# Building a routing matrix from pairs of tokens: one zero-padded matmul of 64 columns, or two row tiles of 32 columns

### What is the reference?

```python
sim = jnp.einsum('pbnhd,hkpd->pbnhk', q, keys)
s, i = jax.lax.top_k(sim, k)                     # k = 8, for each of two halves
all_scores = (sx[..., :, None] + sy[..., None, :]).reshape(b, n, h, k * k)
all_idx = (ix[..., :, None] * nk + iy[..., None, :]).reshape(b, n, h, k * k)   # nk = 64
scores, pk = jax.lax.top_k(all_scores, k)
idx = jnp.take_along_axis(all_idx, pk, axis=-1)
w_down, w_up = key_in[idx], key_out[idx]
o = jnp.einsum('bnd,bnhkd->bnhk', inputs, w_down)
o = jax.nn.gelu(o, approximate=False) * jax.nn.softmax(scores, axis=-1)
return jnp.einsum('bnhk,bnhkd->bnd', o, w_up)
```

### Which lines change?

The two tokens of a pair are no longer kept apart by zero columns. Each takes one half of TensorE's rows: a matmul of 64 partitions and 32 columns with the upper 64 rows of `left` and `right`, and one with the lower 64, each writing a PSUM bank of its own. A pair and part thus takes two matmuls where it took one. `right` has 32 columns in place of 64, so three of the four passes are half as long. The build is done in four pieces per tile (NB = 4, in odd groups, 16 pairs each) in place of eight, and ScalarE evicts both banks of a piece (128 x 1024) in one instruction. The mask `upper` needs one half only.

```diff
-    MQ = P // 2 // NG
+    NB = 4
+    MQ = P // 2 // NB
...
-            upper = b.sb("upper", [P, 2, HK], F16)
+            upper = b.sb("upper", [P, HK], F16)
...
-            right = b.sb("right", [P, 2, 2, HM, 2 * NJ], F16)
+            right = b.sb("right", [P, 2, 2, HM, NJ], F16)
...
-                        h = q // (NG // 2)
+                        h = q // (NB // 2)
                         pe.wait_ge(factors_ready, 2 * u + h + 1)
-                        wait_count(pe, A_ready, NG * u + q - 1)
+                        wait_count(pe, A_ready, NB * u + q)
                         for n in range(MQ):
                             m = (q * MQ + n) % HM
                             for part in range(2):
-                                mm = pe.matmul(psA[:, q % 2, n * 2 * NJ:(n + 1) * 2 * NJ], left[:, h, m, :],
-                                               right[:, h, part, m, :], start=(part == 0), stop=(part == 1))
+                                for s in range(2):
+                                    rows = slice(64 * s, 64 * s + 64)
+                                    mm = pe.matmul(psA[:, s, n * NJ:(n + 1) * NJ], left[rows, h, m, :],
+                                                   right[rows, h, part, m, :], start=(part == 0), stop=(part == 1))
                         mm.then_inc(built, 1)
...
-                            if has(t + 1):
-                                build(t + 1, g)
+                            if g % 2 == 1 and has(t + 1):
+                                build(t + 1, g // 2)
...
-                            if has(t + 1):
-                                act.wait_ge(built, NG * (t + 1) + g + 1)
+                            if g % 2 == 1 and has(t + 1):
+                                q = g // 2
+                                act.wait_ge(built, NB * (t + 1) + q + 1)
                                 wait_count(act, prod_ready, NG * t)
-                                dst = A[:, 1 - k, :, :].rearrange("p j (s m) -> p j s m", s=2)[:, :, :, g * MQ:(g + 1) * MQ]
-                                src = psA[:, g % 2, :].rearrange("p (m s j) -> p j s m", s=2, j=NJ)
+                                dst = A[:, 1 - k, :, :].rearrange("p j (s m) -> p s j m", s=2)[:, :, :, q * MQ:(q + 1) * MQ]
+                                src = psA[:].rearrange("p s (m j) -> p s j m", j=NJ)
                                 act.activation(dst, src, ACT.Copy, scale=PS / WS).then_inc(A_ready, 1)
...
-                            dve.wait_ge(A_ready, NG * t + NG)
+                            dve.wait_ge(A_ready, NB * t + NB)
...
-                            wait_count(dve, built, NG * (u - 1) + (NG // 2) * (h + 1))
+                            wait_count(dve, built, NB * (u - 1) + (NB // 2) * (h + 1))
                             dve.tensor_tensor(cells(left[:, h]), count(P), row(0, P), ALU.is_equal)
                         elif stage == 1:
-                            dve.tensor_tensor(cells(right[:, h, 0]), count(NK), row(1, NK), ALU.is_equal)
+                            dve.tensor_tensor(cells(right[:, h, 0]), count(NJ), row(1, NJ), ALU.is_equal)
                         elif stage == 2:
-                            dve.tensor_tensor(cells(right[:, h, 1]), cells(right[:, h, 0]), row(3, NK), ALU.mult)
+                            dve.tensor_tensor(cells(right[:, h, 1]), cells(right[:, h, 0]), row(3, NJ), ALU.mult)
                         else:
-                            dve.tensor_tensor(cells(right[:, h, 0]), cells(right[:, h, 0]), row(2, NK), ALU.mult
+                            dve.tensor_tensor(cells(right[:, h, 0]), cells(right[:, h, 0]), row(2, NJ), ALU.mult
                                               ).then_inc(factors_ready, 1)
```

More of the change, by code:

```diff
@@ L837, in picks @@
                             dve.drain()
-                            dve.tensor_scalar(upper[:, 0, :], ixy[:, 1, :], float(NJ), None, ALU.is_ge)
-                            dve.tensor_scalar(upper[:, 1, :], ixy[:, 1, :], float(NJ), 1.0, ALU.is_ge, ALU.subtract)
+                            dve.tensor_scalar(upper[:], ixy[:, 1, :], float(NJ), None, ALU.is_ge)
                         else:
@@ L852, in picks @@
                             dve.scalar_tensor_tensor(out=cat[:, 0, :, :], in0=twice(ixy[:, 0, :]), scalar=2.0,
-                                                     in1=twice(upper[:, 0, :]), op0=ALU.mult, op1=ALU.add)
-                            dve.scalar_tensor_tensor(out=cat[:, 1, :, :], in0=upper[:], scalar=-float(NJ),
+                                                     in1=twice(upper[:]), op0=ALU.mult, op1=ALU.add)
+                            dve.scalar_tensor_tensor(out=cat[:, 1, :, :], in0=twice(upper[:]), scalar=-float(NJ),
                                                      in1=twice(ixy[:, 1, :]), op0=ALU.mult, op1=ALU.add)
```

### Where does the old version spend its time?

The page is one execution under the profiler, slowest core; times in us unless marked ns, Lnnn a source line. Parts: engine busy times, 40 slices in busy tenths (PEclk is TensorE's granted clock), DMA queues, the critical chain, the costliest instruction groups (busy, mean ns, idle before and its releaser), DMA issues. The chain is left out here.

```text
span 2710.6 us, 64808 instructions; the slowest of 8 cores (2703.4 to 2710.6 us)
## 1 busy us (share of the span) xinstructions
PE 2308.7 (85%) x25320; PEld 1688.0 (62%) x25320; DVE 2239.4 (83%) x6746; ACT 1596.2 (59%) x2746; POOL 217.4 (8%) x196
## 2 busy tenths in 40 slices
PE   4479999999999999966999875799999989779996
PEld 3167878878888877943565561688878864332323
DVE  7799999999999999638988847999999836659974
ACT  4457767777777777654666432576777751026772
POOL 3300000000000000001433330000000001010000
PEclk7589999999999999988999985999999989878998
DMA  8301000000000000010000033000000010021101
GB/s 229 99 35 68 6 6 6 6 8 6 6 6 6 6 6 4 2 55 0 1 1 1 1 84 120 4 6 6 6 8 4 2 33 1 14 80 38 45 16 45
DMA packets 63680, 72.98 MB, mean 27 GB/s; under 512 B 30928, under 2 KB 55568, under 8 KB 61968
## 3 DMA queue, kind: packets, MB, share of 16 engines
q1 hardware_dynamic: 63376, 68.84, 8.5%
HBM read 49.64 MB, written 19.19 MB: 25 GB/s over the span
## 5 line engine op out<-in xcount | busy, mean ns | idle before, releaser
L592 PEld LDWEIGHTS peer0b_psO<-peer_yTp,peer_keyin 128*128 128x128 f16 x6144 | 365.7, 98 | 36.9 <-issue 0.3
L592 PE MATMUL peer0b_psO<-peer_yTp,peer_keyin 128*128 128x128 f16 x6144 | 386.4, 220 | 0.0
L617 PE MATMUL peer0b_psX<-peer_keyout,peer0b_GP 128*128 128x256 f16 x3072 | 377.1, 273 | 0.0
L617 PEld LDWEIGHTS peer0b_psX<-peer_keyout,peer0b_GP 128*128 128x128 f16 x3072 | 283.2, 98 | 29.6
L717 ACT ACTIVATE peer0b_G<-peer0b_psO 128x512 f32<-128x512 f32 x256 | 153.1, 598 | 147.4 <-PE peer0b_psO L592 147.0
L764 DVE TENSOR_TENSOR peer0b_psO<-peer0b_G,peer0b_A 128x512 f32<-128x512 f32 x256 | 177.7, 694 | 54.3 <-ACT peer0b_G L717 54.1
L701 ACT ACTIVATE peer0b_GP<-peer0b_psO 128x512 f16<-128x512 f32 x256 | 152.4, 595 | 117.2 <-PE peer0b_psO L602 116.1
L631 PE MATMUL peer0b_psA<-peer0b_right,peer0b_left 128*128 128x64 f16 x4096 | 163.7, 195 | 40.3 <-DVE peer0b_right L790 40.3
L592 PEld LDWEIGHTS peer1b_psO<-peer_yTp,peer_keyin 128*128 128x128 f16 x3072 | 182.9, 98 | 17.8
L592 PE MATMUL peer1b_psO<-peer_yTp,peer_keyin 128*128 128x128 f16 x3072 | 193.4, 220 | 0.0
L617 PE MATMUL peer1b_psX<-peer_keyout,peer1b_GP 128*128 128x256 f16 x1536 | 188.4, 273 | 0.0
(11 more groups left out here) (442 smaller groups left out, 4731.4 us busy)
## 6 DMA issues: line engine op xcount, KB each, us to landing
peer_yTp<-yT_scratch SPq DMA_DIRECT2D x48, 128.0 KB, 2.0
all_x<-in_x SPq DMA_DIRECT2D x4, 1024.0 KB, 12.2
peer0a_raw<-in_key_inT SPq DMA_DIRECT2D x16, 256.0 KB, 3.4
yT_scratch<-peer0a_yTh SPq DMA_DIRECT2D x16, 256.0 KB, 3.8
peer0b_G<-in_key_out SPq DMA_DIRECT2D x16, 256.0 KB, 3.1
keys_scratch<-peer_keyin SPq DMA_DIRECT2D x2, 2048.0 KB, 7.9
keys_scratch<-peer_keyout SPq DMA_DIRECT2D x2, 2048.0 KB, 7.3
peer_keyin<-keys_scratch SPq DMA_DIRECT2D x2, 2048.0 KB, 14.3
```

The lines of the kernel that those rows point to most:

```text
L592: mm = pe.matmul(bank(t, g)[:, j * P:(j + 1) * P], keyin[:, kp, at:at + P], yTp[:, t % RT, yp, h, :], start=(j == 0 and h == 0 and n == 0) ...
L617: mm = pe.matmul(psX[:, k, 0:D], GP[:, g % RING, gp, j * P:(j + 1) * P], keyout[:, kp, jj * D:(jj + 1) * D], start=(jj == 0 and n == 0), s ...
```

### What were the times without the change?

| | us |
|---|---|
| median of three runs | 2720.54 |
| lowest, highest of them | 2712.79, 2977.8 |
| the profiled execution's own time | 2712.67 |
| its span, slowest core (core 2) | 2710.6 |
| spans of all eight cores | 2703.4 to 2710.6 |
| granted TensorE clock of the cores, mean over the span | 0.931 to 0.941 |
| busy in the span: TensorE matmuls / VectorE / ScalarE | 2308.7 / 2239.4 / 1596.2 |
| first to last start of a `peer0` build matmul | 128.5 to 1148.0 |

### What happened to the run time?

Change in run time: -2.5%.

The changed kernel takes 2654.73 us (median of 4 runs, 2652.5 to 2809.09). Against the kernel before the ratio is 0.9747, with an interval of 0.9701 to 0.9793: faster by about 2.5%.

The account below looks back on a forecast made before the run. TensorE was taken to set the pace in the two PEER stages, with VectorE nearly full too. From 2720 us, 67 us came off for waits and the copy, 42 us were added for array turns: about 2695 us, range 2625 to 2865.

Parts of the forecast that it names:

- The forecast case: Whole kernel: 67 us removed by shorter passes and one copy fewer, 42 us added by array turns, giving about 2695 us.
- VectorE's term: PEER stages, before a build: shorter passes over `right` give TensorE back at most its wait for VectorE, 0.8 us per tile.
- ScalarE's term: Before a subtraction: dropping the 0.61 us copy of A in an even group shortens the 1.50 us wait by some 0.6 us.
- TensorE's term: Build matmuls: a pair costs 29 ns, build stays 3.7 us per tile; eight turns per tile add 42 us of 63 us.
- The strongest way to the other side: Build: weight loading or issuing keeps each of 256 matmuls at 29 ns, adding 178 us, about 2870 us; slower over 2%: 0.37.
- The fast case of the prediction: Build: halves run at half the spacing and the turn is cheap, some 2620 us; faster by over 2% had 0.34.
- the 67 us removed: PEER stages: wait before builds and copy of A together save 1.4 us per tile, over 48 tiles.

### Why was the prediction right in direction and too small in size?

Forecast were 2695 us, 25 us less than before, in a range of 2625 to 2865 us; measured were 2654.73 us, and a ratio of 0.9747. The forecast case had the sign of each of its three terms right (VectorE's wait and ScalarE's copy removed, turns of the array added), but gave under half of the gain; faster by over 2% had a chance of 0.34 only, less than the 0.37 of slower by over 2%.

**The main cause of the gain is VectorE's shorter passes.** Without the zero columns `right` has 1024 elements per pass and not 2048, and a pass takes 692 ns for 1225 ns, six times in a tile. With only that done in the kernel before (and the second token of each pair left out), the span fell by 51.6 us, from 2710.6 to 2659.0 us; the whole change brought 58.7 us. The waits of TensorE for VectorE before a build, 7.2 us in a stretch of 9.25 tiles, went to nothing. The other way round, the changed kernel with passes of 2048 elements ran at 2692.84 us at best, 40 us above the 2652.5 us of the changed one.

**VectorE's term was sized too small.** It was taken as the wait before a build, 0.8 us per tile and 37 us in 48; the passes alone gave 51.6 us. The wait was read from 300 us in the middle of `peer0`, where the first tiles of a stage don't show. Over the whole execution TensorE waited 69.7 us for VectorE before builds, up to 8.6 us at once, and with the short passes alone 25.5 us: 44.2 us of the 51.6 us. Where the other 7 us lie was not read. And this wait is not the only place where VectorE's lateness can come out. When only the cadence of builds was changed to four per tile, no build in that middle window waited for VectorE, yet the lateness came out one chain further on, as a second wait per tile before a subtraction: pass, product, ScalarE's copy, subtraction.

**ScalarE's term had the right mechanism and was a little too big.** The copy of A ahead of the exponential and its table loads was to give 0.6 us per tile, 29 us. Moving that copy alone cut the wait of 1.50 us to 1.00 us and the span by 20.3 us; in the changed kernel the wait is 0.90 us.

**TensorE's term was the one that missed most.** A pair of row-tiled matmuls was expected to cost what the one of 64 columns cost, 29 ns, and the turns between whole array and halves to cost 42 us on top. Measured is a pair in 25 ns (starts 12.5 ns apart), and a turn in and out at about 0.2 us (0.10 us in, 0.09 us out), four times a tile. 0.76 us per tile of turns, 36 us, is near the forecast; but 4.4 ns less for each of 128 pairs give 0.56 us, 27 us, back, which the sum had not. Net it is 3.96 us per tile for 3.76, some 10 us, where 42 us were forecast. This term is worked out from distances between starts; no run has it alone. The sum of the parts is then -51.6 - 20.3 + 10 = -62 us, for the measured -58.7 us.

**The strongest way to the other side did not come, and the runs show why.** It was that every one of the 256 matmuls costs 29 ns on its own, 178 us in all. A matmul that follows one of its own half indeed costs 24 ns: with the same matmuls ordered half by half a build took 1.61 us for 0.89 us, and the kernel 2757.9 us. The floor is there, but for each half; alternating hides one half behind the other. The fast case of the prediction, some 2620 us if the halves ran at half the spacing with a cheap turn, did not come either: a pair takes 25 ns and not half of 29. It was also not added up: half of 3.7 us less in 48 tiles is 89 us, which with the 67 us removed from 2720 us gives an estimate of 2564 us before any turn. The Trainium skill, TensorEngine Tiling (Array Packing), section Instruction Overhead, gives about 60 cycles of overhead to each matmul, which at the full clock of 2.4 GHz is an estimate of 25 ns; the trace agrees with its 24 ns within one half, and differs in the alternating order, where it shows 12.5 ns.

**Merging the builds was worth its place.** With eight row-tiled builds per tile in place of four the kernel took 2714.8 us, as long as before: four more turns cost 0.84 us per tile, the copy stood in ScalarE's way again, and 0.34 us per tile went into builds that waited for the copy of the one before. The Trainium skill, TensorEngine Tiling (Array Packing), section Key Properties, says that a change of tiling mode drains the engine; the trace agrees as far as it goes, with about 0.2 us lost on a way in and out, though no row shows the drain itself.

What stays open is what sets the 24 ns within one half. When the halves alternate, each starts a matmul every 25 ns, so the 12.5 ns are that same pace twice over. The 32 columns alone don't explain it: at the pace of a matmul of 512 columns, which in the changed kernel starts 0.21 us ahead of the next, they are an estimate of 13 ns. Weight loads or issuing remain, and so does the PSUM bank: each half wrote a bank of its own, so that alternating halves also alternated banks. No run parted these.

### What carries over to other kernels?

Zero padding that only keeps two things apart on one engine is paid for on the engine that writes the zeros: look there first for what a denser layout brings, here 52 of 59 us, though the change is written on TensorE. When two row tiles replace one padded matmul, alternate the halves and group the matmuls, since within its own half a matmul took 24 ns, and each turn of the array cost about 0.2 us; TensorE itself gained nothing from the row tiles here (3.96 us per tile for 3.76). And a wait names only where lateness comes out: compare all waits of the full engine before and after, as a shifted schedule may merely move one, and read them over the whole stage, as its first tiles can wait longer than those in the middle.

### What did the runs show of the hardware?

Row-tiled matmuls of 64 rows and 32 columns start 12.5 ns apart when they alternate between halves (and PSUM banks), and 24 ns apart within one half; a whole-array matmul of 64 columns takes 29 ns. Going from whole-array matmuls to row tiles costs 0.10 us and going back about 0.09 us. One ScalarE copy of 128x1024 across two PSUM banks takes 1.03 us where two of 128x512 take 0.60 us each. A VectorE pass over float16 takes 692 ns for 1024 elements per partition, 1225 ns for 2048 and 2286 ns for 4096.
